# Moving depthwise-convolution taps between VectorE, ScalarE and GpSimd in four of sixteen MLP chunks

**Profile.** The page is one execution under the profiler, slowest core; times in us unless marked ns, Lnnn a source line. Parts: engine busy times, 40 slices in busy tenths (PEclk is TensorE's granted clock), DMA queues, the critical chain, the costliest instruction groups (busy, mean ns, idle before and its releaser), DMA issues.

```text
span 257.2 us, 4344 instructions; the slowest of 8 cores (255.9 to 257.2 us)
## 1 busy us (share of the span) xinstructions
PE 237.9 (93%) x1440; PEld 184.6 (72%) x1440; DVE 205.4 (80%) x361; ACT 194.0 (75%) x402; POOL 147.6 (57%) x179
## 2 busy tenths in 40 slices
PE   8989989999999999999999998998998778968795
PEld 8868877788798778788788786897886534448241
DVE  0873698889888896979797989878776789998954
ACT  1283788978979967978978888688767599991570
POOL 0265408745446856756976847969544276761660
PEclk9999999999999999999999999999999999999999
DMA  6996445666526852424333100769100000000004
GB/s 151 283 285 217 79 156 134 184 216 169 199 83 131 279 164 48 127 76 120 112 104 119 41 0 3 200 251 329 41 0 1 3 0 0 0 3 0 1 3 163
DMA packets 14071, 28.75 MB, mean 112 GB/s; under 512 B 1632, under 2 KB 1760, under 8 KB 13536
## 3 DMA queue, kind: packets, MB, share of 16 engines
q1 hardware_dynamic: 14048, 28.47, 37.2%
HBM read 27.41 MB, written 1.05 MB: 111 GB/s over the span
## 4 chain that ended last, share of the span: by engine, by line
PE 61%; DVE 18%; ACT 10%; issue 4%; DMA 3%; POOL 3%; SPq 1%; DVEq 0%; ACTq 0%
PE banks L1137 14%; PE banks L1286 9%; PE banks L1208 7%; PE banks L1130 7%; PE banks L1199 6%; PE banks L1425 5%; PE banks L1268 4%; PE banks L1269 4%; DMA ct_raw<-in_ctx_t 3%; DVE conv L1064 3%; DVE chunk_max L1073 3%; DVE banks L1059 3%; ACT probs L601 2%; PE banks L1234 1%; POOL conv L533 1%
## 5 line engine op out<-in xcount | busy, mean ns | idle before, releaser
L473 POOL TENSOR_SCALAR probs<-probs,inv_sum 128x512 f32<-128x512 f32 x60 | 41.3, 703 | 52.1 <-DVE inv_sum L872 52.1
L601 ACT ACTIVATE probs<-banks,neg_max 128x512 f32<-128x512 f32 x60 | 40.9, 695 | 7.0 <-DVE neg_max L867 6.9
L879 DVE TENSOR_TENSOR ptL<-banks,ptH 128x512 fp32r<-128x512 f32 x62 | 39.7, 682 | 2.4 <-ACT ptH L615 1.8
L615 ACT CAST ptH<-banks 128x512 fp32r<-128x512 f32 x62 | 33.5, 591 | 10.5 <-PE banks L1208 10.3
L867 DVE TENSOR_REDUCE neg_max<-banks 128x2 f32<-128x1024 f32 x32 | 38.6, 1216 | 2.8 <-PE banks L1199 2.8
L1208 PE MATMUL banks<-consts,probs 128*128 128x128 f32 x240 | 31.7, 274 | 1.1 <-DVE ptL L879 1.1
L1208 PEld LDWEIGHTS banks<-consts,probs 128*128 128x128 f32 x240 | 27.5, 141 | 5.7 <-issue 2.6
L533 POOL TENSOR_TENSOR conv<-conv,left_tap 128x511 f32<-128x511 f32 x15 | 19.0, 1270 | 12.7 <-DVE conv L1064 12.7
L1130 PE MATMUL banks<-wVH,acts 128*128 128x256 f32 x128 | 23.7, 286 | 0.4 <-DVE w_inv L894 0.4
L1268 PE MATMUL banks<-ptH,vHL 128*128 128x512 f32 x56 | 22.7, 406 | 0.2 <-ACT ptH L615 0.2
L1269 PE MATMUL banks<-ptL,vHL 128*128 128x512 f32 x56 | 22.0, 393 | 0.0
(11 more groups left out here) (170 smaller groups left out, 611.4 us busy)
## 6 DMA issues: line engine op xcount, KB each, us to landing
prep<-in_w SPq DMA_DIRECT2D x48, 256.0 KB, 3.4
stage<-in_wk SPq DMA_DIRECT2D x8, 256.0 KB, 4.7
stage<-in_wq SPq DMA_DIRECT2D x8, 256.0 KB, 4.5
stage<-in_wv SPq DMA_DIRECT2D x8, 256.0 KB, 4.7
stage<-in_wo SPq DMA_DIRECT2D x8, 256.0 KB, 5.3
act_out<-in_w SPq DMA_DIRECT2D x2, 1024.0 KB, 8.2
act_q<-in_w SPq DMA_DIRECT2D x2, 1024.0 KB, 9.0
x_sb<-in_x SPq DMA_DIRECT2D x2, 512.0 KB, 6.4
```

The costliest lines, as they stand in the source:

```text
L473: pool.tensor_scalar(tile, tile, inv_sum[:, u % 2, q:q + 1], 1.0, ALU.mult, ALU.mult).then_inc(probs_done, 1)
L601: act.activation(probs_tile(u, q), scores[:, u % 2, q], ACT.Exp, bias=neg_max[:, u % 2, q:q + 1], accum_out=row_sum[:, u % 2, q:q + 1]).th ...
L615: act.copy(pt_tile(ptH, u, q), turned[:, q]).then_inc(pt_high, 1)
L879: dve.tensor_tensor(pt_tile(ptL, u, q), turned[:, q], pt_tile(ptH, u, q).bitcast(F32), ALU.subtract).then_inc(pt_low, 1)
```

**Starting point.**

| what | value |
|---|---|
| time, median of 3 runs (lowest to highest) | 260.14 us (259.75 to 260.47) |
| profiled execution: its time, its span on the slowest core | 258.94 us, 257.2 us |
| spans of the 8 cores | 255.9 to 257.2 us |
| TensorE matmul busy, whole span | 237.9 us (93%) |
| VectorE busy | 205.4 us (80%) |
| ScalarE busy | 194.0 us (75%) |
| GpSimd busy | 147.6 us (57%) |
| MLP up projection, convolution and silu | about 203.4 to 235.9 us of the span |

**Task.**

```python
x = x + tanh(g_xattn[0]) * cross_attention(layernorm(x), ctx, ctx)   # 8 x 512 x 512, 16 heads of 64
h = bit_linear(layernorm(x), w1)                                     # 512 -> 2048 channels
h = depthwise_conv1d(h.transpose(0, 2, 1), conv_w, conv_b)           # 3 taps along the 512 tokens, per channel
h = silu(h.transpose(0, 2, 1))
x = x + tanh(g_ffn[0]) * bit_linear(h, w2)                           # 2048 -> 512

def bit_linear(x, w):
    return einsum('bsd,hd->bsh', act_quant(x), weight_quant(w))
# act_quant(x): scale = 127 / max|x| of the token, round, clip, divide again
```

**Modification.** Chunks 0 and 1 are treated as the last one was: ScalarE makes only the middle product, and VectorE makes and adds the right and then the left tap. In chunks 8 and 11 ScalarE makes all three products, VectorE adds nothing, and GpSimd adds the right product and then the left one. A buffer `right_tap` and two semaphores are new, and the waits count chunks within their own lists. Over the 16 chunks each engine keeps its number of instructions: VectorE 17 tap instructions, ScalarE 31 products, GpSimd 15 additions.

```diff
+LEFT_BY_DVE, RIGHT_BY_ACT = (0, 1, FC - 1), (8, 11)
+LEFT_BY_POOL = tuple(f for f in range(FC) if f not in LEFT_BY_DVE)
+RIGHT_BY_DVE = tuple(f for f in range(FC) if f not in RIGHT_BY_ACT)
+def nth_of(chunks, f):
+    return chunks.index(f) + 1
...
 # GpSimd
-            for f in range(FC - 1):
-                pool.wait_ge(right_added, f + 1)
+            def add_right_product(f):
+                n = nth_of(RIGHT_BY_ACT, f)
+                pool.wait_ge(right_product, n)
+                tile = conv[:, f % CONV_BUFS, 0:S - 1]
+                pool.tensor_tensor(tile, tile, right_tap[:, n - 1, 0:S - 1], ALU.add).then_inc(right_summed, 1)
+                wait_apart(pool, right_summed, n)
+            for f in LEFT_BY_POOL:
+                if f in RIGHT_BY_ACT:
+                    add_right_product(f)
+                else:
+                    pool.wait_ge(right_added, nth_of(RIGHT_BY_DVE, f))
                 tile, left = conv[:, f % CONV_BUFS, 1:S], left_tap[:, f % CONV_BUFS, 1:S]
                 pool.tensor_tensor(tile, tile, left, ALU.add).then_inc(conv_done, 1)
...
 # ScalarE, tap_products(f)
-                if f < FC - 1:
-                    wait(act, conv_done, f + 1 - CONV_BUFS)
+                if f in LEFT_BY_POOL:
+                    wait(act, conv_done, nth_of(LEFT_BY_POOL, f) - CONV_BUFS)
                     act.activation(left_tap[:, f % CONV_BUFS, 1:S], hidden(f)[:, 0:S - 1], ACT.Copy, scale=taps[:, f, 0:1])
                 wait(act, act_done, f + 1 - CONV_BUFS)
                 act.activation(conv[:, f % CONV_BUFS], hidden(f), ACT.Identity, ...).then_inc(products_done, 1)
+                if f in RIGHT_BY_ACT:
+                    act.activation(right_tap[:, nth_of(RIGHT_BY_ACT, f) - 1, 0:S - 1], hidden(f)[:, 1:S], ACT.Copy,
+                                   scale=taps[:, f, 2:3]).then_inc(right_product, 1)
...
 # VectorE
-            def add_right(f):
+            def add_taps(f):
+                if f in RIGHT_BY_ACT:
+                    return
                 dve.wait_ge(products_done, f + 1)
                 tile = conv[:, f % CONV_BUFS]
                 dve.scalar_tensor_tensor(tile[:, 0:S - 1], hidden(f)[:, 1:S], taps[:, f, 2:3], ...).then_inc(right_added, 1)
-                if f == FC - 1:
-                    dve.wait_ge(right_added, FC)
+                if f in LEFT_BY_DVE:
+                    dve.wait_ge(right_added, nth_of(RIGHT_BY_DVE, f))
                     dve.scalar_tensor_tensor(tile[:, 1:S], hidden(f)[:, 0:S - 1], taps[:, f, 0:1], ...)
...
 # TensorE, before it overwrites a hidden bank
-                wait(pe, right_added, f + 1 - UP_BANKS)
+                if f >= UP_BANKS:
+                    taps_read(f - UP_BANKS)   # waits for right_product, left_added or right_added of that chunk
```

More of the change, by code:

```diff
@@ L253, in gated_cross_attention_block @@
             conv, left_tap = sb("conv", [P, CONV_BUFS, S], F32, mlp), sb("left_tap", [P, CONV_BUFS, S], F32, mlp)
+            right_tap = sb("right_tap", [P, len(RIGHT_BY_ACT), S], F32, mlp)
             xn, xq = sb("xn", [P, TC, D], F32, mlp), sb("xq", [P, TC, D], BF16, mlp)
@@ L286, in gated_cross_attention_block @@
         up_gain_done = sem("up_gain_done")
-        max_read, last_conv_done = sem("max_read"), sem("last_conv_done")
+        max_read, left_added = sem("max_read"), sem("left_added")
+        right_product, right_summed = sem("right_product"), sem("right_summed")
         stored = sem("stored")
@@ L762, in tap_products @@
                 act.activation(conv[:, f % CONV_BUFS], hidden(f), ACT.Identity, bias=conv_bias[:, f:f + 1], scale=taps[:, f, 1:2]).then_inc(products_done, 1)
+                if f in RIGHT_BY_ACT:
+                    act.activation(right_tap[:, nth_of(RIGHT_BY_ACT, f) - 1, 0:S - 1], hidden(f)[:, 1:S], ACT.Copy,
+                                   scale=taps[:, f, 2:3]).then_inc(right_product, 1)
             def silu(f):
-                if f < FC - 1:
-                    act.wait_ge(conv_done, f + 1)
+                if f in LEFT_BY_POOL:
+                    act.wait_ge(conv_done, nth_of(LEFT_BY_POOL, f))
                 else:
-                    act.wait_ge(last_conv_done, 1)
+                    act.wait_ge(left_added, nth_of(LEFT_BY_DVE, f))
                 if f < FC // 2:
@@ L1064, in add_right @@
                 dve.scalar_tensor_tensor(tile[:, 0:S - 1], hidden(f)[:, 1:S], taps[:, f, 2:3], tile[:, 0:S - 1], ALU.mult, ALU.add).then_inc(right_added, 1)
-                if f == FC - 1:
-                    dve.wait_ge(right_added, FC)
-                    dve.scalar_tensor_tensor(tile[:, 1:S], hidden(f)[:, 0:S - 1], taps[:, f, 0:1], tile[:, 1:S], ALU.mult, ALU.add).then_inc(last_conv_done, 1)
+                if f in LEFT_BY_DVE:
+                    dve.wait_ge(right_added, nth_of(RIGHT_BY_DVE, f))
+                    dve.scalar_tensor_tensor(tile[:, 1:S], hidden(f)[:, 0:S - 1], taps[:, f, 0:1], tile[:, 1:S], ALU.mult, ALU.add).then_inc(left_added, 1)
             def largest(f):
@@ L1080, in _ @@
                 if f >= TAP_LATER:
-                    add_right(f - TAP_LATER)
+                    add_taps(f - TAP_LATER)
             for f in range(FC - TAP_LATER, FC):
-                add_right(f)
+                add_taps(f)
             for f in range(FC - MAX_LATER, FC):
@@ L1399, in turn_chunk, with taps_read @@
                 mm.then_inc(max_turned, 1)
+            def taps_read(f):
+                if f in RIGHT_BY_ACT:
+                    pe.wait_ge(right_product, nth_of(RIGHT_BY_ACT, f))
+                elif f in LEFT_BY_DVE:
+                    pe.wait_ge(left_added, nth_of(LEFT_BY_DVE, f))
+                else:
+                    pe.wait_ge(right_added, nth_of(RIGHT_BY_DVE, f))
             for f in range(FC):
-                wait(pe, right_added, f + 1 - UP_BANKS)
+                if f >= UP_BANKS:
+                    taps_read(f - UP_BANKS)
                 if f < EARLY:
@@ L1415, in _ @@
                 if i == 1:
-                    pe.wait_ge(right_added, f + 1)
+                    taps_read(f)
                 keep_warm(hidden(FC - 4), END_WARM[i])
```

**Outcome.** Change in run time: +0.58%.

The changed kernel took 261.25 us (median of 22 runs), the kernel before 260.02 us beside it (22 runs). The ratio is 1.0058 with a 95% interval of 1.004 to 1.0076: slower by about 1.5 us. Later the two were run once more beside each other, 261.39 (6 runs) against 259.84 us (13 runs), ratio 1.0055 (1.0036 to 1.0073).

A forecast was written before the change was run, and what follows sets the result against it. VectorE bounds the convolution stage from chunk 3, ScalarE close behind. Opening nil, VectorE's 1.3 us saving turned into waiting as ScalarE becomes the bound, some 0.2 us later at the end: 260.3 us, range 259.4 to 261.1.

The forecast's parts named there:

- The opening: Stage start: two new left taps, some 0.7 us each, fall into VectorE's waits; chunk 3's right tap again at 209.9 us.
- The bound passing to ScalarE: Chunk 14: ScalarE's middle product ready at 230.3 to 230.4 us, VectorE's former start 230.40; the 1.3 us saved become waiting.
- The size with a full clock: Stage end: chunk 15 about 0.5 us late for its two taps, last maximum some 0.2 us after 235.15.
- the row of chunk 14's middle product: ScalarE, chunk 14: middle product starts 0.57 us after the left one and is there 0.83 us later.
- The strongest counter-case: Opening: ScalarE gains 1.1 us on VectorE, whose saving reaches the end, 259.2 us; faster by over 0.3% given chance 0.16.
- GpSimd's second addition: Chunks 8 and 11: GpSimd's second addition has slack, as silu comes two chunks later; no cost claimed.

**Why the prediction was wrong.**

The forecast was no change, 260.3 us in a range of 259.4 to 261.1. Measured were 261.25 us against 260.02 of before, about 1.5 us slower by the ratio of 1.0058. Below, the stage is the time from VectorE's first scaling of 128 columns to the reciprocal behind the last largest magnitude.

- **The main cause.** ScalarE's two added right products, in chunks 8 and 11, made the kernel slower. ScalarE was hardly faster than VectorE in this stage before, 1.75 against 1.86 us a chunk, so the products delayed everything behind them. With these two products left out and all the rest of the change kept, the stage took 31.88 us in cores of full clock; with them it took 33.04, and before the change 32.38. The time of the kernel without them was 1.0001 of before (0.9966 to 1.0037), that of the change 1.0058 (1.004 to 1.0076).
- **The opening: right, but for 0.1 us.** The forecast was that VectorE's two new left taps fall into time in which it waited for ScalarE. With that part alone the kernel took 0.9986 of before (0.9964 to 1.0007), and the stage with a full clock was 0.08 us longer.
- **The bound passing to ScalarE: right, though not where it was expected.** VectorE was spared two taps of 0.67 us and waited 1.9 us for ScalarE instead. The forecast read the switch off at chunk 14; the wait came ahead of chunks 9, 12 and 15, and ahead of 14 there was none.
- **The size with a full clock: the failing step.** The forecast compared ScalarE and VectorE at chunk 14 alone, found them level, put the taps of chunk 15 at 0.5 us late and allowed 0.2 us for the end. Those taps were 1.0 us late. ScalarE gains 0.1 us a chunk on VectorE, so the tightest place is the first right tap behind the second added product. That is chunk 12, and its tap came 0.44 us later than before, counted from the stage's start. From there on VectorE had no idle time to win it back, and its tap of chunk 14 was 0.44 us late as well. The forecast also took 0.83 us for the row of chunk 14's middle product, which took 0.94, but VectorE came after its end and lost nothing by that. Chunk 15 added 0.55 us, of which the reuse of a buffer explains 0.2: its middle product waits until silu of chunk 12 has ended, and with a fourth buffer the stage was 32.82 instead of 33.04 us. Of the 1.0 us the last largest magnitude, which used to wait 0.26 us for TensorE and now follows VectorE's queue, absorbed a third, about as forecast. The stage grew by 0.66 us, in place of 0.2.
- **TensorE's clock: missing from the forecast, a second failing step.** In some cores the granted clock falls from full to 0.50, the lower of its levels of 2.4 and 1.2 GHz, a few us before the stage ends, where TensorE waits for silu: with the change it was busy for 0.89 us in each of two windows of 2 us there. Eight matmuls of ones, which only keep TensorE busy, then take 1.71 us instead of 0.89, and the stage's end hangs on TensorE's list behind silu of chunk 12. That silu was delayed by the whole of the two products, 1.2 us, and nothing absorbs it: such cores had a stage of 33.1 us before (one core) and 34.1 to 34.5 with the change (four). With the two products left out that silu ended as early as before again, 26.0 us into the stage, and such cores had 32.9 to 33.3 us. The Trainium skill, page "TensorE: Matmul & The Clock Gate", section "Wait — 56ns, not 53.3ns?", gives 106.7 and 55.6 ns from one 128-column matmul to the next at the two levels, a factor of 1.92. The trace agrees in the factor, with 1.71 to 0.89 us.
- **Why the slowest core shows the larger figure.** The metric is the slowest of eight cores. In all 21 executions counted in the first comparison the slowest core of the changed kernel had a mean clock under 0.989. The mean doesn't say where the clock fell, but in the eight profiled executions the two go together: all 22 cores whose clock fell near the stage's end were under 0.989, and 22 of the 25 cores under it had fallen there. In the second comparison (12 executions of before, 6 of the change), cores with a mean clock of 0.99 or more had a median span of 256.4 us before and 257.1 after, 0.7 more; those under 0.989 had 257.5 and 258.7, 1.2 more; and the slowest core of an execution 258.0 and 259.6. Six more matmuls of ones ahead of the transposes of chunk 11, and again of chunk 12, kept the clock full at the stage's end in the profiled execution, and all eight stages were 33.01 to 33.05 us.
- **What stays open.** A time gain from keeping the clock full wasn't shown: that kernel's ratio to before was 1.0009 (0.9965 to 1.0053), and in 6 of its 9 executions the slowest core still had a mean clock under 0.989. The step from 1.2 us in the cores of low clock to 1.6 in the slowest core isn't attributed. Whether the change also makes the fall more frequent isn't settled: 20 of 48 cores were under 0.989 in the second comparison against 39 of 96 of before beside it, but 103 of 168 in the first, where no clocks of before are on record.
- **The strongest counter-case was the wrong one.** It was that ScalarE gains at the opening by the products that it no longer makes. It was idle for 1.14 us there instead, waiting for VectorE's scaling of chunk 2, which now stands behind the left tap of chunk 0.
- **GpSimd's second addition: harmless, as forecast.** With both additions kept and only ScalarE's products left out, the stage went 0.5 us under that of before. In the change itself ScalarE had no gap from chunk 2 to chunk 14, so silu never waited for GpSimd there.

The forecast rested on the distance from one start to the next on ScalarE, 0.57 us for an outer product. The Trainium skill, page "ScalarE: Activation LUTs", section "What ACT_TABLE_LOAD costs", puts an ACTIVATE at 186 ns + 0.833 ns an element, 93 ns more for each pointer operand, and the overlap of neighbours at about 93 ns. By that the distance would be an estimated 0.61 us for 511 elements and one pointer. The trace shows 0.57, with rows of 0.69 to 0.84 us, an overlap of 0.12 to 0.27; the measurement decides.

**What to carry to other kernels.**

Work moved from the bounding engine to one that is 6% faster turns the bound round, even when the numbers of instructions come out equal; compare the two at the first consumer behind each piece of moved work, where the receiver has had no time to catch up, and not at the end of the stage alone. Follow the delay through each chain that can end the stage, also the one that ends it when TensorE's clock is low: slack on one path is none on another, and the slowest of eight cores picks the worst. A stage length by core, read from one anchor to another in each core's trace, resolved 0.04 us here, where the times of whole runs could not resolve 0.5.

**What the runs showed of the hardware that was not expected.**

- Cores run the same stage to within 0.04 us of each other as long as the clock is full. The fall of the clock differs from core to core in the same execution, on the same work: in the windows from 24 to 26 and 26 to 28 us of its own stage TensorE was busy for 0.89 and 0.89 us in core 3 of the change, where the clock fell in the second one, and for 0.89 and 0.89 us in the seven cores where it stayed full. With the added matmuls of ones it was 2.00 and 2.00 us, and no core fell. What picks the core is open.
- A fall at the opening of the stage cost nothing: with the change, cores with and without one had the same stage, 33.02 to 33.05 us. Only the fall near the end lengthened the stage.
- ScalarE's rows grew while it ran without a gap, the middle product from 0.77 us in chunk 2 to 0.94 in chunk 14, at an unchanged distance of 1.75 us from chunk to chunk. After a short stop, ahead of chunk 15, it was 0.78 again. A consumer gets such a product later than its start and a fresh row suggest: with the fourth buffer this cost 0.17 of the 0.37 us gained.
